# Score matmuls paired over two row quarters, P*V by sequence, layer 0, modulation rows and load order reworked in a four-layer conditioned transformer

## The edit

- Scores of two units are issued together, alternating between two 32-row quarters of TensorE and between banks S and D.
- P*V has one matmul for each sequence (64 columns of weights, 34 moving) in place of one for a pair of sequences (128 and 68); two units share a bank, and VectorE merges both in one reciprocal and one multiplication.
- In layer 0 the product with the context writes tokens by sequence directly; the step that transposed it back (YB) and the copies that reordered tokens are gone, and the second norm works on tokens by sequence with rows loaded for it. The norm's gain and bias are spread over the partitions by a matmul and not by a load.
- The modulation rows of layers 0 to 3 lie in different partitions of one buffer. The loads are in another order, and most became steps of the merged order; the store of layer 0's rows and their loads stand ahead of layer 1's weights.
- The string of turns is another one.

The diff, cut to its core:

```diff
-    steps += [(0, "CTX", e) for e in range(2)] + [(0, x, 0) for x in ("Y0", "YB", "LN2", "LX2", "SILU", "XU", "O")]
+    steps += [(0, "CTX", e) for e in range(2)] + [(0, x, 0) for x in ("Y0", "LN2", "LX2", "SILU", "XU", "O")]
...
-        steps += [(l, "Q", 0), (l, "K", 0), (l, "V", 0)]
-        for u in range(UNITS + 2):
-            steps += [(l, "S", u)] * (u < UNITS) + [(l, "T", u - 1)] * (1 <= u <= UNITS) + [(l, "PV", u - 2)] * (u >= 2)
+        steps += [(l, "K", 0), (l, "Q", 0), (l, "V", 0)]
+        steps += [(l, "S", 0), (l, "T", 0), (l, "S", 1), (l, "T", 1), (l, "PV", 0), (l, "T", 2), (l, "PV", 1), (l, "T", 3), (l, "PV", 2), (l, "PV", 3)]
...
-    steps = [(0, "CQ", 0), (0, "E", 0)] + [(1, "E", c) for c in range(4)] + [(2, "WLOAD", 0)] + [(2, "E", c) for c in range(4)]
+    steps = [(0, "NORM", 0), (0, "CQ", 0), (0, "E", 0), (0, "STORE", 0), (0, "ROWS", 0), (1, "LOAD", 0)]
+    steps += [(1, "E", c) for c in range(4)] + [(1, "ROWS", 0), (1, "LOAD", 1), (1, "LOAD", 2)]
+    steps += [(2, "LOAD", 3)] + [(2, "E", c) for c in range(4)] + [(2, "LOAD", 0), (2, "LOAD", 1), (2, "LOAD", 2)]
...
-            bank = "SD"[i % 2]
+            for u in (JOINT * i, JOINT * i + 1):
+                bank = "SD"[u % JOINT]
+                count[owner, bank] = count.get((owner, bank), 0) + 1
+                uses[s, l, stage, u] = ((owner, bank), count[owner, bank])
+            continue
+        elif stage == "PV" and i % JOINT:
+            uses[s, l, stage, i] = uses[s, l, stage, i - 1]
+            continue
...
-        param_slots = [sb("params0", [BATCH, PARAM_VECS[2], D]), sb("params1", [BATCH, PARAM_VECS[1], D])]
-        params = [param_slots[l % 2][:, 0:PARAM_VECS[l], :] for l in range(LAYERS)]
-        mod_rows = sb("mod_rows", [BATCH, 2, 4, D])
-        shift_part = sb("shift_part", [BATCH, 2, D])
+        params = sb("params", [P, max(PARAM_VECS), D])
+        norm_row = params[96:97, 0:2, :].rearrange("p a d -> p (a d)")
+        mod_rows = sb("mod_rows", [P, 2, 4, D])
+        shift_part = sb("shift_part", [P, 2, D])
...
+                def load_mod0(s):
+
+                    for c in range(PAIRS):
+                        for e in range(2):
+                            row = mods_v[s, 0, 1][2 * c + e:2 * c + e + 1, 0:2 * D]
+                            sp.dma_start(seq_mod[s][64 * e:64 * e + 64, c, :, :].rearrange("p m d -> p (m d)"), row.to_broadcast([T, 2 * D])).then_inc(seq_mod_loaded[s], 16)
+                    gates = mods_v[s, 0, 1][:, 2 * D:4 * D].unsqueeze(0).to_broadcast([TL, GB, 2 * D])
+                    sp.dma_start(flat(mod[s][1][:, 2:4, :]), gates).then_inc(mod_loaded[1][s], 16)
+
...
+                sp.dma_start(norm_row, d["norm0"].unsqueeze(0)).then_inc(norm_loaded, 16)
                 sp.dma_start(xs[0][:, :, :], d["x"][0]).then_inc(x_loaded[0], 16)
-                load_shared(flat(mod[0][0][:, 0:2, :]), "norm0", 2 * D, mod_loaded[0][0])
+                sp.dma_start(flat(squares[:, :, :]), d["squares"]).then_inc(const_loaded, 16)
+                load_att(0, 1, att_loaded[0, "k"])
                 sp.dma_start(flat(cond_t[:, :, :]), d["cond_t"]).then_inc(cond_loaded, 16)
                 sp.dma_start(cond_rows[:, :], d["cond"]).then_inc(cond_loaded, 16)
-                sp.dma_start(flat(squares[:, :, :]), d["squares"]).then_inc(const_loaded, 16)
-                sp.dma_start(cols[:, :], d["cols"]).then_inc(const_loaded, 16)
-                load_att(0, 1, att_loaded[0, "k"])
+                sp.dma_start(cols[:, :], d["cols"]).then_inc(cols_loaded, 16)
                 sp.dma_start(xs[1][:, :, :], d["x"][1]).then_inc(x_loaded[1], 16)
-                load_shared(flat(mod[1][0][:, 0:2, :]), "norm0", 2 * D, mod_loaded[0][1])
                 load_att(0, 0, att_loaded[0, "q"])
                 sp.dma_start(w_mod[0], d["w_mod0"]).then_inc(wmod_loaded[0], 16)
-                load_shared(flat(params[0]), "params0", PARAM_VECS[0] * D, params_loaded[0])
-                load_shared(rows[:, 0:ROW_COLS["bfc1"]], "rows_att", ROW_COLS["bfc1"], rows_loaded)
+                load_params(0)
+                for c in (ROW_COLS["bq0"], ROW_COLS["bv"]):
+                    sp.dma_start(rows[:, c:c + D], d["rows_att"][c:c + D].unsqueeze(0).to_broadcast([P, D])).then_inc(rows0_loaded, 16)
                 load_att(0, 2, att_loaded[0, "v"])
+                load_att(0, 3, att_loaded[0, "o"])
                 sp.dma_start(w_mod[1], d["w_mod1"]).then_inc(wmod_loaded[1], 16)
-                load_shared(flat(params[1]), "params1", PARAM_VECS[1] * D, params_loaded[1])
-                load_att(0, 3, att_loaded[0, "o"])
-                load_layer(1)
+                load_params(1)
...
                 for s, l, stage, i in STEPS:
-                    if stage == "E" and l == 0:
+                    if stage == "STORE":
+                        sp.wait_ge(mods_folded, 1)
+                        sp.dma_start(mods[:, 0:2 * MODS], own(mod_rows, 0).rearrange("b h s d -> b (h s d)")).then_inc(mods_stored[0], 16)
+                        load_params(2)
+                        sp.dma_start(rows[:, D:4 * D], d["rows_att"][D:4 * D].unsqueeze(0).to_broadcast([P, 3 * D])).then_inc(rows_loaded, 16)
+                    elif stage == "ROWS" and l == 0:
+                        sp.wait_ge(mods_stored[0], 16)
                         for s in R:
-                            load_mod(s, 0, 1)
-                    elif stage == "WLOAD":
-
+                            load_mod0(s)
+                    elif stage == "ROWS":
+                        for s in R:
+                            load_mod(s, 1, 0)
+                    elif stage == "LOAD" and i == 0:
+                        sp.dma_start(w_att[l][:, 0:3, :, :], d[f"w_att{l}"][:, 0:3]).then_inc(att_loaded[l, "qkv"], 16)
+                        load_att(l, 3, att_loaded[l, "o"])
+                    elif stage == "LOAD" and i == 1:
+                        sp.dma_start(w1[l][:, :, :], d[f"w1_{l}"]).then_inc(w1_loaded[l], 16)
+                    elif stage == "LOAD" and i == 2:
+                        sp.dma_start(w2[l][:, :, :], d[f"w2_{l}"]).then_inc(w2_loaded[l], 16)
+                        if l == 2:
+                            sp.dma_start(reorder[:, :, :, :].rearrange("p a t n -> p (a t n)"), d["reorder"]).then_inc(reorder_loaded, 16)
+                    elif stage == "LOAD":
                         wait_full(sp, PREP, 1, "E", 3)
                         sp.dma_start(w_mod[l], d[f"w_mod{l}"]).then_inc(wmod_loaded[l], 16)
...
+                    if stage == "NORM":
+                        pe.wait_ge(consts_set, 1)
+                        pe.wait_ge(norm_loaded, 16)
+                        ins = nc.tensor.matmul(bank(PREP, l, stage)[:, :], ones[96:97, :], norm_row, start=True, stop=True)
...
+                                a = by_seq2(o[:, :])[:, k, t * TL:(t + 1) * TL, :] if stage == "XT" else o[:, (k * TT + t) * P:(k * TT + t + 1) * P]
+                                ins = nc.tensor.transpose(a, xm[s][:, t, k * P:(k + 1) * P], ident)
...
+                                c, e = divmod(b, 2)
+                                ins = nc.tensor.matmul(o[64 * e:64 * e + 64, c * D + m * P:c * D + (m + 1) * P], q_t[s][:, m, b * T:(b + 1) * T],
+                                                       ctx0[s][:, m, e, c, :], start=True, stop=True)
...
-                        r = slice(ROWS * i, ROWS * i + ROWS)
                         for n in range(PAIRS * KT):
                             pair, m = n // KT, n % KT
                             for e in range(2):
                                 c = (2 * pair + e) * T
-                                ins = nc.tensor.matmul(o[64 * e:64 * e + 64, n * P:(n + 1) * P], q_t[s][r, m, c:c + T],
-                                                       k_heads[s][r, m, :, c:c + T], start=True, stop=True)
+                                for u in (JOINT * i, JOINT * i + 1):
+                                    r = slice(ROWS * u, ROWS * u + ROWS)
+                                    ins = nc.tensor.matmul(bank(s, l, stage, u)[64 * e:64 * e + 64, n * P:(n + 1) * P], q_t[s][r, m, c:c + T],
+                                                           k_heads[s][r, m, :, c:c + T], start=True, stop=True)
+                                    if n == PAIRS * KT - 1 and e == 1:
+                                        filled(ins, s, l, stage, u)
+                        continue
                     elif stage == "T":
 
...
+                        g = i % JOINT
                         for c in range(PAIRS * KT):
-                            pair, hp = c // KT, c % KT * UNITS + i
-                            ins = nc.tensor.matmul(o[:, c * 4 * VW:(c + 1) * 4 * VW], probs_t[s][:, i % 2, c * P:(c + 1) * P],
-                                                   v_heads[s][:, 2 * pair:2 * pair + 2, hp, :, :].rearrange("p b e d -> p e b d"), start=True, stop=True)
+                            pair, m = c // KT, c % KT
```

(76 more changed lines are left out.)

232 lines of the change are left out of this document (116 added, 116 removed).

## What the kernel has to compute

```python
# layer 0: linear attention (softmax of q over features, of k over time)
q = softmax(xn @ Wq + bq, axis=-1); k = softmax(xn @ Wk + bk, axis=1); v = xn @ Wv + bv
ctx = einsum('bnhd,bnhl->bhdl', k, v); y = einsum('bnhd,bhdl->bnhl', q, ctx)
h = layer_norm(y, sn_g, sn_b) * (1.0 + scale) + shift      # scale, shift = silu(cond) @ emb_W + emb_b
x = x + gate * (silu(h) @ out_W + out_b)
# layers 1 and 2: c6 = silu(cond) @ Wc + bc gives two shifts, scales and gates
xm = layer_norm(x) * (1 + sc_msa) + sh_msa
w = softmax(einsum('bqhc,bkhc->bhqk', q, k) * scale_q)     # q, k, v = xm @ W + b
x = x + g_msa * (einsum('bhqk,bkhc->bqhc', w, v) @ Wo + bo)
x = x + g_mlp * (gelu(modulated_norm(x) @ W1 + b1) @ W2 + b2)
# layer 3: the same form with rmsnorm; every dense product is act_quant(x) @ weight_quant(w).T + b
# with weights rounded to -1, 0, 1 and activations to 8 bits
```

## Baseline

| what | value |
|---|---|
| time, three runs | 307.27 us median, 306.66 to 308.0 |
| span of the profiled execution, slowest of 8 cores | 303.0 us (the cores took 290.4 to 303.0) |
| busy in it | TensorE 253.7, its weight loads 199.3, VectorE 192.1, ScalarE 127.0, GpSimd 56.4 us |
| chain that ended last | TensorE 54%, VectorE 13%, issue 11%, DMA 6%, GpSimd 6% |
| score matmuls in all | 16.3 + 14.8 us of TensorE, 384 instructions |
| P*V matmuls in all | 32.6 us, 192 instructions |
| merge on VectorE in all | reciprocals 4.9 us, multiplications 13.9 us |
| moved by DMA | 26.51 MB, 18.42 MB of them in the first 100 us |

### Its profile

How to read it: one execution, slowest core, us unless ns; L and a number is a source line. 1 busy time by engine, 2 the same in 40 slices (tenths; PEclk the granted TensorE clock), 3 DMA queues, 4 the chain that set the end, 5 groups by cost and what they waited for, 6 DMA issues and landing times.

```text
span 303.0 us, 4132 instructions; the slowest of 8 cores (290.4 to 303.0 us)
## 1 busy us (share of the span) xinstructions
PE 253.7 (84%) x1490; PEld 199.3 (66%) x1490; DVE 192.1 (63%) x458; ACT 127.0 (42%) x205; POOL 56.4 (19%) x61
## 2 busy tenths in 40 slices
PE   0489894899999699989999998999797899956674
PEld 0365472448789488878788985788676787742153
DVE  1967673696686772827474428686368668687843
ACT  0531013126763148354952210466583762533241
POOL 6105022137200220202000002443102102102100
PEclk9999997799999999999975557999999565597559
DMA  5999594899500530412300000031002000000001
GB/s 135 184 296 314 182 222 138 175 357 215 209 0 4 155 124 0 158 50 69 141 2 0 0 0 1 12 138 71 0 0 71 1 2 1 0 0 2 17 0 52
DMA packets 6995, 26.51 MB, mean 87 GB/s; under 512 B 1144, under 2 KB 1792, under 8 KB 5640
## 3 DMA queue, kind: packets, MB, share of 16 engines
q1 hardware_dynamic: 6848, 26.00, 29.0%
q0 software_dynamic: 128, 0.26, 0.3%
HBM read 25.47 MB, written 0.79 MB: 87 GB/s over the span
## 4 chain that ended last, share of the span: by engine, by line
PE 54%; DVE 13%; issue 11%; DMA 6%; POOL 6%; ACT 5%; SPq 2%; ACTq 0%; DVEq 0%; POOLq 0%
PE bankY L421 11%; PE bankD L421 9%; PE bankY L556 8%; PE bankS L582 7%; PE bankT L549 5%; DMA w_att<-in_w_att 4%; PE bankS L543 3%; PE bankD L543 3%; PE bankT L421 3%; DMA mods<-mod_rows 2%; POOL rstd L820 2%; DVE xm L851 2%; DVE q_max L859 1%; DVE xm L1076 1%; POOL xm L818 1%
## 5 line engine op out<-in xcount | busy, mean ns | idle before, releaser
L820 POOL TENSOR_TENSOR rstd<-var_eps,minus_half 128x2 f32<-128x2 f32 x16 | 13.9, 870 | 129.7 <-DVE var_eps L949 123.5
L556 PEld LDWEIGHTS bankY<-v_heads,probs_t 128*128 128x128 f32 x192 | 31.8, 251 | 2.3 <-DVE xm L1076 1.6
L556 PE MATMUL bankY<-v_heads,probs_t 128*128 128x68 f32 x192 | 32.6, 331 | 0.6 <-DVE xm L1076 0.5
L582 PE MATMUL bankS<-w,k_heads 128*128 128x256 f32 x128 | 30.3, 382 | 0.0
L720 ACT ACTIVATE probs<-probs 128x512 f32<-128x512 f32 x24 | 15.0, 630 | 31.2 <-DVE probs L1065 30.9
L582 PEld LDWEIGHTS bankS<-w,k_heads 128*128 128x128 f32 x128 | 23.8, 190 | 3.1 <-issue 0.2
L549 PE MATMUL bankT<-squares,probs 128*128 128x128 f32 x96 | 20.1, 347 | 4.6 <-ACT probs_t L726 2.8
L828 POOL TENSOR_TENSOR xs<-xs,mod 128x512 f32<-128x512 f32 x14 | 18.7, 1334 | 23.4 <-DVE xm L863 12.8
L549 PEld LDWEIGHTS bankT<-squares,probs 128*128 128x128 f32 x96 | 14.1, 181 | 9.3 <-issue 5.3
L421 PE MATMUL bankT<-region,silu_t 128*8 128x512 f32 (+1 forms) x36 | 15.2, 549 | 5.3 <-DMA region<-in_w_mod 4.4
L421 PE MATMUL bankY<-w_att,x_t 128*128 128x256 f32 x64 | 15.7, 388 | 2.5 <-issue 1.4
(11 more groups left out here) (193 smaller groups left out, 496.3 us busy)
## 6 DMA issues: line engine op xcount, KB each, us to landing
mod<-mods SPq DMA_DIRECT2D x14, 512.0 KB, 5.1
w<-in_w SPq DMA_DIRECT2D x4, 1024.0 KB, 17.5
region<-in_raw SPq DMA_DIRECT2D x4, 1024.0 KB, 7.2
region<-in_w_mod SPq DMA_DIRECT2D x2, 1536.0 KB, 12.9
w_att<-in_w_att SPq DMA_DIRECT2D x6, 256.0 KB, 11.7
w_att<-in_w_att SPq DMA_DIRECT2D x2, 768.0 KB, 13.8
rows<-in_rows_att SPq DMA_DIRECT2D x1, 640.0 KB, 11.2
xs<-in_x SPq DMA_DIRECT2D x2, 256.0 KB, 5.3
```

What stands on the lines that cost most here:

```text
L556: ins = nc.tensor.matmul(o[:, c * 4 * VW:(c + 1) * 4 * VW], probs_t[s][:, i % 2, c * P:(c + 1) * P], v_heads[s][:, 2 * pair:2 * pair + 2, ...
L582: ins = nc.tensor.matmul(banks[s, "S"][:, t * D:(t + 1) * D], hid[s][:, i % 2, j * GT + t * P:j * GT + (t + 1) * P], w2[l][:, f, :], start ...
L820: nc.gpsimd.tensor_tensor(rstd[s][:, :], var_eps[s][:, :], minus_half[:, :], ALU.pow).then_inc(rstd_ready[s], 1)
```

## Measured

The kernel now needs 6.5% less time.

The changed kernel takes 286.99 us (median of five runs) where the kernel before took 306.66 us in the same series: a ratio of 0.9355, interval 0.9264 to 0.9446, or some 20 us less. The forecast was 292 us. In some executions of every one of these kernels one die of the chip, or both, runs at a lower clock and some per cent slower; a ratio leaves those out, a median with a wide range beside it may contain them, and "undisturbed" names the others.

The account below looks back on a forecast made before the run. The prediction took TensorE to bound the kernel from about 67 us on, with loads holding layer 0 before that. Layer 0 9, scores 8 and merge 2 made 19 us off, less 4 given back: 292 us, range 281 to 304.

Parts of the forecast that it names:

- TensorE bounds the kernel from layer 1 on: Whole kernel from about 67 us: TensorE busy nearly all of every attention and MLP stretch, clock falling to 0.59 and 0.69.
- P*V: I count nothing: Attention's P*V: 8 wide matmuls (1.11 us) become 16 with 64 columns of weights, taken as 1.09 us; no gain counted.
- Scores: at best half, I take 8 us: Attention scores, 24 units, 31.1 us: alternating two row quarters can at best halve that; 8 us taken.
- Key weights: 5 us off the 12.08: Layer 0 loads: key weights move from seventh to fourth in the queue; 5 us off the chain's 12.08 us wait.
- Rows of layer 0 no longer queue, and the transposes back go: 4 us: Layer 0: modulation rows no longer queue behind layer 1's weights and the transposes back go; another 4 us off.
- Merge: 2 us: VectorE's attention merge falls to about half, some 9 us; 2 us may lie on the path, in the last layer.
- Given back 4 us: Whole kernel: 4 us lost to denser TensorE work at a lower granted clock and new waits of one in-order queue.
- The opposite outcome that was named: Row quarters not overlapping, P*V 1.5 us a unit (9 us more), layer 1 held up 10 us: 317 us; slower 0.08.

## Looking back

### Why the time fell nearly as forecast, and which terms were wrong

The change made the kernel 0.9355 of its time (0.9264 to 0.9446), some 20 us; 15 us had been forecast as 19 saved less 4 given back. The direction was right and the size nearly so, but most terms were not: the one counted as nothing was the largest, and two were higher than what could be shown of them. That the sum came near is in good part luck.

**Main cause.** The gain comes from three parts that were worth little, or less than nothing, without each other: the new attention (scores in pairs, P*V by sequence), the new order of steps, and the shorter layer 0 with its loads. The part with the highest price in the changed kernel is P*V by sequence. Each part was left as before once. With P*V put back as it was in the otherwise changed kernel (one matmul with 128 columns of weights for two sequences, a bank and a merge by unit) the time was 1.0218 of the kernel before, and some 25 us over the changed kernel (311.6 us against 286.99): more than the whole gain. With attention and order changed but layer 0, its loads and the copies that reorder tokens as before it was 303.65 us, 0.9953 of the kernel before. With everything changed but the order it was 325.62 us, though there the new loads collided with the old order. So the parts do not add: the new attention in the kernel before, in its old order, took 307.8 and 310.6 us where that kernel took 304 to 305.

Of the 25 us for P*V, 9.8 belong to the bank that must be merged before the next unit: narrow matmuls with a bank and a merge by unit took 296.76 us, and TensorE waited 12.4 us for the merge, against 0.7. Some 15 belong to the wide matmuls and the longer merge that goes with them. All of these prices were taken in an order that was made for the new form.

**"TensorE bounds the kernel from layer 1 on": right only with its clock.** Its busy time fell by 25.6 us, its idle time rose by 6.8, and the span fell by 18.8. What decides how much of the saved work reaches the end is whether the engine is given other work meanwhile, and at which clock it runs. With the attention alone changed, TensorE waited 3.32 us for the softmax at 83.7 us, and from 84 to 102 us its granted clock was 0.60 where the kernel before had 1.00; time at 1.2 GHz over the execution (2 x (1 - mean granted clock) x span, mean of the eight cores) was 102 us against 76, which at half speed is 13 us of work, if TensorE limits all of it. The whole change has 69 us. Over the kernels compared the time at low clock ranks almost as the measured time does (69 us at 286.99; 74 at 290.14; 75 at 291.44; 80 at 296.76; 82 at 303.65; 102 at some 309 and 312; 122 at 325.62); the kernel before (76 at 306) is the exception, and it had the most work to do. That the clock falls behind gaps was seen where a gap was added, and again in the changed kernel: behind its waits of 3.17 us (until 42.7 us) and 3.98 us (until 56.8 us) it was 0.50 from 44 to 50 us and from 58 to 64 us. The low stretch that the slowest core of the kernel before had from 150 to 180 us began in nearly gapless work; core 3 did not have it at all, and why it began stays open. The Trainium skill, "TensorE: Matmul & The Clock Gate", section "HAM oscillation — how this bites in real kernels", describes idle gaps of TensorE that return it to half rate; the stretch behind the 3.32 us wait agrees, with 0.60 against 1.00, the one from 150 us does not.

**"P*V: I count nothing": wrong, the largest miss.** The step argued from the scores, where 16 instructions with 64 columns of weights took 1.09 us, that 16 for P*V would take what 8 wide ones did (1.11 us). But the scores' instructions move 128 columns each and these move 34: a unit takes 0.66 us, and in all 18.4 us against 32.6. The changed kernel's context product has the same weights (128 rows, 64 columns) and moves 128 columns: 16 of those take 1.09 us. Only the number of instructions was compared, not what each of them has to stream. The Trainium skill, "TensorEngine Tiling (Array Packing)", section "Tiling Modes", lists two tiles for 128 rows by 64 columns that work in parallel; the 0.66 us for two halves against 1.11 agree with that.

**"Scores: at best half, I take 8 us": the mechanism right, its worth not shown to be that high.** A pair of units takes 1.1 us where one took 1.09, the full factor of two, and all scores 14.1 us of TensorE where they took 30.0. Issued unit after unit, the same matmuls took 21.7 us, and the time was 290.14 us: of 7.6 us that the alternation saves TensorE, 3.1 us reach the end. The rest is idle time, since the softmax of a pair follows on the other engines and takes as long as before. The other 8.3 us should mostly come from issuing two units back to back, which already lets the second start 0.5 us into the first; what they are worth in time was not measured. The Trainium skill, "TensorE: Matmul & The Clock Gate", section "Part 3: Packing small matmuls — row/col tiling", says that weights load beside a running matmul only where the row groups differ; the two orders of the same instructions, 14.1 and 21.7 us, agree.

**"Key weights: 5 us off the 12.08": a misread row.** The forecast read a piece of 12.08 us in the chain of waits as the load of the first key weights and took 5 us off it for their better place in the queue. That piece follows the queue instruction at 8.88 us, which is the load of the value weights, behind 640 KB of bias rows. The key weights were issued at 3.53 us and nothing stood long on them; and TensorE itself idled only 1.1 us before that value projection. What held the start was the head of the queue as a whole: TensorE's first work on tokens began at 10.9 us before and 8.5 us after, the first key projection at 13.1 and 10.3 us, and the second stream's norm at 11.6 and 9.5 us. Putting the head of the queue back gave 291.19 us in the one run that can be compared, and the same median span over the cores (281.1 against 281.2 us), so 0 to 4 us.

**"Rows of layer 0 no longer queue, and the transposes back go: 4 us": right in sum, for the second reason.** With the transposes back restored the time was 291.44 us, 4.5 us more. With layer 1's weights again ahead of the rows it was 287.76 us, no change that can be told from noise. The 4.39 us wait for layer 2's modulation weights went because the order uses them later: it is gone with the new order and the old loads too, and in the old order with the new loads it was 27.53 us.

**"Merge: 2 us": too small in its context.** VectorE's merges fell from 18.8 to 8.2 us as forecast; but their price is the wait of TensorE for the shared bank, 12.4 us when each unit has to be merged first, and 9.8 us of time.

**"Given back 4 us": half right.** The allowance was for a lower clock and for new waits. The clock turned out a gain of the whole change (69 us low against 76), and a debt only in the partial versions. The new waits are there: TensorE's idle time rose by 6.8 us, and that is all of the difference between the 25.6 us of work saved and the 18.8 us by which the span fell. The opposite outcome that was named (row quarters that do not overlap, P*V at 1.5 us a unit) did not occur; the way in which this change really does become slower is an order that does not fit it: 307.8 and 310.6 us with the attention alone, 325.62 us with all but the order.

What stays open: how the some 17 us between the kernel with attention and order (303.65) and the whole change (286.99) divide among the parts. The transposes back account for 4.5 us as measured in the changed kernel, the start of the queue for 0 to 4. ScalarE's copies of transposed tokens, which no longer reorder, fell from 19.9 to 13.5 us in all, and low clock from 82 to 69 us; neither was tried by itself. Where the time lies can be read from both traces. At the second stream's norm of layer 1 the changed kernel is some 7 us ahead (median of the cores 60.0 against 67.3 us). Three later stretches are shorter by some 5 us together though the clock is 1.00 in both kernels: 33.7 against 35.5 us from the second stream's second norm of layer 1 to its norm of layer 2, 29.3 against 31.4 between the two streams' second norms of layer 2, and 25.9 against 27.0 from there to the second stream's norm of layer 3. In the second of them four cores of the kernel with attention and order had a clock of 0.86 and took 35.5 us. So a good part of the gain that is not attention or order arises behind layer 0, and the forecast had no term for it.

### What to carry to other kernels

Price a matmul by what it loads and what it streams, and then ask what the others do meanwhile: halving one TensorE step in a fixed order of steps can open a wait (3.32 us here) and cost clock, so the order has to be made anew together with the step, and with the loads. Before a duration in the chain is put down to a load, find the queue instruction in front of it and read which one it is. Before the busy times of two groups are added, see whether they overlap: the two banks' scores, issued unit after unit, show 14.8 us each and 21.7 us together. And undo the parts in the changed kernel as well as doing them in the old one: P*V undone in the changed kernel cost some 25 us, while P*V and scores done in the old order gained less than nothing.

### What the runs showed of the hardware

- Matmuls of 32 rows and 64 columns of weights that alternate between two row quarters and two column halves run at twice the rate of those that alternate between column halves alone: 32 instructions in 1.1 us against 16 in 1.09. Issued one row quarter after the other, the same 32 take 1.6 us.
- Two matmuls with 64 columns of weights and 34 moving columns take less than one with 128 and 68: 16 in 0.66 us against 8 in 1.11. With 128 moving columns 16 of the narrow ones take 1.09 us.
- At the end of a wait of 3.32 us TensorE's granted clock fell to 0.50 and stayed there from 88 to 104 us, though the engine was busy for 15.68 of these 16 us.
- In one execution of the kernel before, the granted clock from 150 to 180 us was 0.59 on the slowest core and 1.00 on core 3 of the same die, which took 12 us less for the same steps.
